# Fewer TensorE signals in a fused attention and mixture-of-experts kernel

**Profiler page.** The page is one execution under the profiler, slowest core; times in us unless marked ns, Lnnn a source line. Parts: engine busy times, 40 slices in busy tenths (PEclk is TensorE's granted clock), DMA queues, the critical chain, the costliest instruction groups (busy, mean ns, idle before and its releaser), DMA issues.

```text
span 549.1 us, 13112 instructions
## 1 busy us (share of the span) xinstructions
PE 533.8 (97%) x3884; PEld 415.6 (76%) x3884; DVE 354.2 (65%) x1171; ACT 251.2 (46%) x632; POOL 295.0 (54%) x502
## 2 busy tenths in 40 slices
PE   7999999999999999899999999999999999899997
PEld 6999999999975746365888878888788885546555
DVE  5457888888776453921356566565665664399977
ACT  4665655655644123001476766767676651010110
POOL 3100388888888888870046666666766667100000
PEclk8999999999999999799999999999999999989999
DMA  7388667675582772224156666666666643689854
GB/s 213 99 245 273 219 209 240 189 227 202 172 314 91 196 220 101 92 96 106 53 149 190 187 196 191 195 184 191 188 204 186 188 127 106 257 318 333 303 212 138
DMA packets 65956, 104.36 MB, mean 190 GB/s; under 512 B 9856, under 2 KB 52864, under 8 KB 65792
## 3 DMA queue, kind: packets, MB, share of 16 engines
q1 hardware_dynamic: 48160, 63.62, 39.4%
q0 software_dynamic: 12672, 35.14, 17.5%
q10 hardware_dynamic: 5056, 4.75, 2.6%
HBM read 59.84 MB, written 43.65 MB: 188 GB/s over the span
## 4 chain that ended last, share of the span: by engine, by line
PE 91%; DVE 3%; DMA 2%; ACT 1%; issue 1%; POOL 1%; ACTq 0%; POOLq 0%; DVEq 0%; SPq 0%
PE bank L714 18%; PE bank L707 17%; PE bank L979 13%; PE bank L1006 9%; PE bank L749 7%; PE bank L975 5%; PE bank L951 4%; PE bank L875 3%; PE bank L904 3%; PE bank L1003 3%; PE bank L890 3%; PE bank L989 2%; PE bank L759 1%; PE bank L737 1%; PE bank L848 1%; PE bank L860 1%
## 5 line engine op out<-in xcount | busy, mean ns | idle before, releaser
L486 POOL DMA_INDIRECT returned<-arena,back x136 | 131.0, 963 | 93.5 <-DVE back L1463 41.4
L450 POOL DMA_INDIRECT sent<-rows,slot x128 | 125.1, 977 | 33.8 <-issue 26.0
L714 PE MATMUL bank<-hnt,ws_gu 128*128 128x512 f32 x256 | 116.8, 611 | 0.0
L714 PEld LDWEIGHTS bank<-hnt,ws_gu 128*128 128x128 f32 x256 | 49.9, 197 | 57.6 <-issue 56.6
L979 PE MATMUL bank<-w_gu,arena 128*128 x416 | 83.6, 338 | 0.5 <-ACT arena L610 0.5
L979 PEld LDWEIGHTS bank<-w_gu,arena 128*128 128x128 f32 x416 | 65.8, 190 | 0.6 <-issue 0.6
L511 ACT ACTIVATE act_t<-bank 128x512 f32<-128x512 f32 x24 | 14.3, 597 | 105.4 <-PE bank L714 105.4
L1419 DVE TENSOR_TENSOR arena<-bank,arena 128x192 f32<-128x192 f32 x68 | 24.1, 354 | 51.7 <-ACT arena L616 51.7
L638 ACT COPY hnt<-w_gu 128x384 f32 x128 | 56.0, 513 | 0.0
L1537 DVE SCALAR_TENSOR_TENSOR resid<-arena,combine,resid 128x256 f32<-128x256 f32 x128 | 51.8, 483 | 5.9 <-DMA arena<-returned 5.9
L610 ACT COPY arena<-bank 128x512 f32<-128x512 f32 x68 | 39.2, 578 | 33.1 <-PE bank L951 31.6
(11 more groups left out here) (189 smaller groups left out, 929.8 us busy)
## 6 DMA issues: line engine op xcount, KB each, us to landing
arena<-returned SPq DMA_DIRECT2D x16, 1024.0 KB, 6.8
loaded<-sent SPq DMA_DIRECT2D x104, 132.0 KB
w_gu<-w_gate_up SPq DMA_DIRECT2D x16, 384.0 KB
sent<-rows SPq DMA_DIRECT2D x4, 1056.0 KB, 6.6
loaded<-sent SPq DMA_DIRECT2D x128, 33.0 KB
resid<-x SPq DMA_DIRECT2D x16, 256.0 KB, 6.1
att_plain<-ctx_t SPq DMA_DIRECT2D x16, 256.0 KB
att_plain<-ctx SPq DMA_DIRECT2D x16, 256.0 KB, 4.0
```

The source lines that it names most:

```text
L450: pool.indirect_dma_start(out=sent, out_offset=bass.IndirectOffsetOnAxis(ap=slot[:, 2 * b + j, k:k + 1], axis=0), in_=rows[:, u, j, :], in ...
L486: pool.indirect_dma_start(out=returned, out_offset=bass.IndirectOffsetOnAxis(ap=back[:, t:t + 1], axis=0), in_=down_e[u][:, s, :], in_offs ...
L714: last = pe.matmul(bank[:, :], ws_gu[:, c, at:at + P], hnt[:, c, 512 * g:512 * g + 512], start=(c == 0), stop=(c == DC - 1))
```

**Timings so far.**

| what | value |
|---|---|
| time, median of 3 runs (lowest to highest) | 548.49 us (545.08 to 550.42) |
| profiled execution: its own time, and its span | 550.83 us, 549.1 us |
| mean granted TensorE clock, as a share of full speed | 0.988 |
| PE (TensorE matmuls) busy | 533.8 us, 97% of the span, 3884 instructions |
| DVE (VectorE) busy | 354.2 us, 65% |
| ACT (ScalarE) busy | 251.2 us, 46% |
| POOL (GpSimd) busy | 295.0 us, 54% |
| chain that ended last, by engine | PE 91%, DVE 3%, DMA 2%, ACT 1%, issue 1%, POOL 1% |

**Reference program.**

```python
x = x + xattn(layernorm(x), ctx)        # keys and values: 64 of ctx, 64 projected from x; then wo
x = x + ffn(layernorm(x))

def ffn(x):
    probs = softmax(x @ router.T)
    topv, topi = top_k(probs, 4)        # weights normalised to a sum of 1
    routed = sum over the four of  topv * (silu(x @ w_gate[e]) * (x @ w_up[e])) @ w_down[e]
    shared = silu(x @ sw_gate) * (x @ sw_up) @ sw_down
    return routed + sigmoid(x @ sgate_w) * shared
```

**Change tried.** In an attention step TensorE gives four signals in place of twelve: after Wo (`y_psum`, as before), after K (`qk_psum`, for Q and K), after the last group of transposes (`across_psum`, for V, the probabilities' transposes and the three groups of transposes) and at the end of the step (`step_psum`, for scores, attention output, logits and positions). The probabilities' transposes move behind V. In an expert step it gives two in place of four: after the activations' transposes (`turned_psum`, also for the tile's transposes) and after down (`worked_psum`, also for gate and up). All readers wait for the joint counts. ScalarE copies the mixed weights before the transposed tile of the same step, no longer after it. GpSimd's second transfer of a pair no longer waits for `act_e_ready`.

```diff
+        def turned(pair):
+            return pair + 4
+        def worked(pair):
+            return pair + 5 if pair >= 0 else 0
 ...
                 for s in range(2):
                     t = 2 * pair + s
-                    if s == 1:
-                        wait(pool, "act_e_ready", min(pair + 6, pairs))
                     pool.indirect_dma_start(
 ...
 # ScalarE, attention step
-                    wait(act, "v_psum", b + 1)
+                    wait(act, "across_psum", n + 1)
 ...
-                    wait(act, "logits_psum", b + 1)
-                    wait(act, "pos_psum", b)
+                    wait(act, "step_psum", n)
 ...
-                    wait(act, "q_psum", n + 1)
+                    wait(act, "qk_psum", n + 1)
 ...
-                    wait(act, "probst_psum", n)
+                    wait(act, "across_psum", n + 2)
 ...
-                    wait(act, "hnt_psum", b + 1)
+                    wait(act, "across_psum", n + 2)
 ...
-                    wait(act, "ot_psum", n - 1)
+                    wait(act, "across_psum", n + 2)
 ...
 # ScalarE, expert step
                 expert_silu(pair)
+                if mixed(pair + 2):
+                    copy_gate_up(pair + 2)
                 if pair + 2 < pairs:
                     expert_gt(pair + 2)
 ...
-                if mixed(pair + 2):
-                    copy_gate_up(pair + 2)
 ...
-                wait(act, "gu_psum", pair + 1)
+                wait(act, "worked_psum", pair + 1)
 ...
 # TensorE, attention step
-                    projection(n, 0, b_q, "q_psum")
+                    projection(n, 0, b_q, None)
 ...
-                    projection(n, 1, b_k, "k_psum")
-                if there(n - 1):
-                    ...
-                    last.then_inc(S["probst_psum"], 1)
+                    projection(n, 1, b_k, "qk_psum")
 ...
-                    last.then_inc(S["v_psum"], 1)
+                if there(n - 1):
+                    ...
 ...
-                    last.then_inc(S["hnt_psum"], 1)
 ...
-                    last.then_inc(S["ot_psum"], 1)
 ...
-                    last.then_inc(S["xnt_psum"], 1)
+                if n < blocks + 4:
+                    last.then_inc(S["across_psum"], 1)
 ...
-                    last.then_inc(S["scores_psum"], 1)
 ...
-                    last.then_inc(S["o_psum"], 1)
 ...
-                    last.then_inc(S["logits_psum"], 1)
 ...
-                              start=False, stop=True).then_inc(S["pos_psum"], 1)
+                if n >= 0:
+                    last.then_inc(S["step_psum"], 1)
 ...
 # TensorE, expert step (signalled only for the first pairs)
-                    last.then_inc(S["gt_psum"], 1)
+                if signalled:
+                    last.then_inc(S["turned_psum"], 1)
 ...
-                last.then_inc(S["gu_psum"], 1)
+                if signalled:
+                    last.then_inc(S["worked_psum"], 1)
 ...
-                last.then_inc(S["act_et_psum"], 1)
+                last.then_inc(S["turned_psum"], 1)
 ...
-                last.then_inc(S["down_psum"], 1)
+                last.then_inc(S["worked_psum"], 1)
 ...
 # VectorE
-                    wait(dve, "scores_psum", b + 1)
+                    wait(dve, "step_psum", n)
 ...
-                wait(dve, "down_psum", pair + 1)
+                wait(dve, "worked_psum", worked(pair))
```

More of the change, by code:

```diff
@@ L222, in build_xattn_moe @@
             "consts", "dve_consts", "no_rows", "shared_w", "expert_w", "down_w",
-            "x_stats", "x_moments", "x_var", "rstd_ready", "xn_ready", "xnt_psum", "xnt_ready", "xnt_lo_ready",
+            "x_stats", "x_moments", "x_var", "rstd_ready", "xn_ready", "across_psum", "xnt_ready", "xnt_lo_ready",
             "w_hi_ready", "w_lo_ready",
[L225 to L230, removed]
+            "qk_psum", "qt_ready", "kt_ready", "v_ready",
+            "negmax_ready", "probs_ready", "probst_ready",
+            "o_ready", "ot_ready", "ot_lo_ready", "y_psum", "rinv_ready", "attended",
+            "h_stats_s", "h_moments_s", "h_var_s", "hn_ready", "hnt_ready",
+            "step_psum", "logits_ready", "numbered", "named_ready", "breath", "top_val_ready", "top_idx_ready",
+            "onehot_ready", "chosen_ready", "taken_ready", "pos_read", "slot_ready",
             "count_psum", "ends_psum", "table_psum", "route_dve", "route_act", "tables_ready",
-            "gt_psum", "gt_ready", "gu_psum", "gate_e_ready", "act_e_ready",
-            "act_et_psum", "act_et_ready", "down_psum", "down_ready",
+            "turned_psum", "gt_ready", "worked_psum", "gate_e_ready", "act_e_ready",
+            "act_et_ready", "down_ready",
             "gu_copied", "rounded", "dn_copied_act", "dn_copied_dve",
@@ L317, in load_ctx_t @@
             def load_ctx_t(b):
-                wait(sp, "scores_psum", b - 1)
+                wait(sp, "step_psum", b - 1)
                 sp.dma_start(ctxt_sb[b % 2], ctx_t_v[:, :, 256 * b:256 * b + 256]) \
@@ L322, in load_ctx @@
             def load_ctx(b):
-                wait(sp, "o_psum", b - 1)
+                wait(sp, "step_psum", b if b > 1 else 0)
                 sp.dma_start(values[b % 2][0:SEQ, :, :], ctx_v[:, 4 * b:4 * b + 4, :]).then_inc(ctx_in[b % 2], 16)
@@ L368, in _ @@
                                                       "region, at most its count less a tile on")
-                wait(sp, "gt_psum", pair - RING + 1)
+                wait(sp, "turned_psum", pair - RING + 1)
                 wait(sp, "back_ready", (pair - RING) // 2 + 1)
@@ L374, in _ @@
                 sp.dma_start(loaded[:, u, 1, :].bitcast(F32), sent[bass.ds(at[P // size], P), :]).then_inc(tile_in[u], 16)
-            sp.wait_ge(S["down_psum"], pairs)
+            sp.wait_ge(S["worked_psum"], worked(pairs - 1))
             for u in range(DOWNS):
@@ L556, in _ @@
                 if there(n - 2):
-                    wait(act, "o_psum", n - 1)
+                    wait(act, "step_psum", n)
                     act.copy(o_sb.rearrange("p j d -> p (j d)"), b_o[:, :]).then_inc(S["o_ready"], 1)
@@ L566, in _ @@
                 if there(n):
-                    wait(act, "k_psum", n + 1)
+                    wait(act, "qk_psum", n + 1)
                     act.copy(kt.rearrange("p c t -> p (c t)"), b_k[:, :]).then_inc(S["kt_ready"], 1)
                 if there(n - 1):
-                    wait(act, "probst_psum", n)
+                    wait(act, "across_psum", n + 2)
                     act.copy(probst.rearrange("p j q -> p (j q)"), b_p[:, 0:256]) \
@@ L590, in _ @@
                 if there(n + 1):
-                    wait(act, "v_psum", n + 1)
-                    wait(act, "xnt_psum", n + 2)
+                    wait(act, "across_psum", n + 2)
                     act.copy(xnt_hi.rearrange("p c t -> p (c t)"), b_t[:, :]).then_inc(S["xnt_ready"], 1)
@@ L607, in expert_gt @@
             def expert_gt(pair):
-                wait(act, "gu_psum", pair - 1)
-                wait(act, "gt_psum", pair + 1)
+                wait(act, "worked_psum", pair - 1)
+                wait(act, "turned_psum", pair + 1)
                 act.copy(gt[pair % 2].rearrange("p s c q -> p (s c q)"), gt_banks[pair % 2][:, :]) \
@@ L613, in expert_silu @@
             def expert_silu(pair):
-                wait(act, "act_et_psum", pair - 1)
-                wait(act, "gu_psum", pair + 1)
+                wait(act, "turned_psum", turned(pair - 2) if pair > 1 else 0)
+                wait(act, "worked_psum", pair + 1)
                 act.activation(act_e[pair % 2], gu_views[pair % 2][:, :, 0:F], ACT.Silu) \
@@ L635, in copy_gate_up @@
                     act.wait_ge(S["expert_w"], 16 * blocks)
-                wait(act, "gu_psum", pair - 1 if pair > FIRST_MIXED else 0)
+                wait(act, "worked_psum", pair - 1 if pair > FIRST_MIXED else 0)
                 for q in range(4):
@@ L645, in copy_down @@
                     act.wait_ge(S["down_w"], 16)
-                wait(act, "down_psum", pair - 1 if pair > FIRST_MIXED else 0)
+                wait(act, "worked_psum", worked(pair - 2) if pair > FIRST_MIXED else 0)
                 for q in (2, 3):
@@ L774, in projection @@
                                           "xnt_lo_ready", b + 1)
-                last.then_inc(S[name], 1)
+                if name is not None:
+                    last.then_inc(S[name], 1)
             for n in range(-1, blocks + 5):
@@ L823, in _ @@
                             lambda part, c: (w_hi[2], w_lo[2])[part][:, c, :])
-                    last.then_inc(S["v_psum"], 1)
+                if there(n - 1):
+                    wait(pe, "probs_ready", n)
+                    wait(pe, "pos_read", n - 5)
+                    wait(pe, "logits_ready", n - 4)
+                    for j in range(2):
+                        last = pe.transpose(b_p[:, P * j:P * j + P].bitcast(F32R), probs_r[:, j, :],
+                                            ident_r[:, :])
                 if 0 <= n - blocks < FB:
@@ L861, in _ @@
```

(43 more changed lines are left out.)

**Outcome.** Slower: a run takes 0.58% more time than it did.

The changed kernel takes 551.64 us (median of 33 runs, 549.53 to 554.5), the kernel before 549.13 us: a ratio of 1.0058, 95% interval 1.0043 to 1.0073. It is slower by 0.6%, about 3 us.

A forecast was written before the change was run, and what follows sets the result against it. The prediction took TensorE, busy 97% of the span, to bound the kernel where the change acts. From 548.5 us it took off 4 us for removed signals, nothing for later consumers: 544.5 us, range 535 to 552.

The forecast's parts named there:

- The gain: TensorE's stream: about 260 signals removed; half at 0.06 us each give 8 us, none gives nothing; middle taken, 4 us.
- What it had noted first: Attention, V's last two products with a signal: next group starts after 0.24 us, two plain pitches of 0.12; no cost seen.
- the 0.06 us at the transposes: Attention, four transposes behind V: 0.30 us to the next group, at most 0.06 over plain pitch, perhaps the weight load.
- the one on attention: Attention steps: ScalarE's four copies start together behind one signal, about 1 us later, covered by the Wo and Q products.
- The slower case: Attention: late copies make TensorE wait 0.5 us in each of 17 steps; 8.5 us lost, 557 us; slower by over 1%: 0.14.
- The expert stage: Expert step: silu waits for down's end, transposed tile ready at 332.60, needed at 332.87; fits with 0.27 us to spare.
- GpSimd's transfers: GpSimd's transfers end early enough either way, with or without the later signals.

**Why the prediction was wrong.**

The forecast was 544.5 us, 4 us faster; the kernel became about 3 us slower (551.64 us, ratio 1.0058).

**The main cause.** In the one step after the last attention block, where the pipeline starts to drain, ScalarE's copy of the probabilities' transposes now waits for the joint signal behind the last transposes. Its in-order stream holds a table load of 1.28 us and two silus of 1.08 us between that copy and the copy that the logits need. Before, they ran under TensorE's up products; now TensorE idles 0.51 + 1.86 us, and is granted 0.59 of its clock from 172 to 176 us, soon after. The drain of the attention pipeline, from the last scores to the last logits, takes 54.62 us in place of 50.10 us. Giving that one copy its own signal again, with everything else as changed, brought the drain to 50.45 us and the ratio to 0.9992 (0.9966 to 1.0018); making that one copy late in the kernel before, with all its signals, brought 54.24 us and 1.0041 (1.0001 to 1.0081). The Trainium skill, "ScalarE: Activation LUTs", section "What ACT_TABLE_LOAD costs", gives about 1283 ns for the load; the trace agrees with 1.28 us. The same section of the Trainium skill adds a drain of about 1380 ns to each switch to another table set; here the load starts 0.02 us after the operation before it ends, and the silu 0.01 us after the load, so none is seen.

**The gain was mis-sized.** The prediction priced half of 260 removed signals at up to 0.06 us each and took the middle, 4 us. Measured: at most 0.27 us over 15 attention steps, some 105 signals, so about 0.003 us each; and nothing over 14 expert pairs, 39.71 us in both kernels. What it had noted first, that a signal after V's products shows no gap, was the right reading; the 0.06 us at the transposes belonged to their own pace, which stayed (0.34 us for four without a signal). The Trainium skill, "TensorE: Matmul & The Clock Gate", section "The cost: per-tile semaphore tail", prices an increment at 26.3 ns where every tile of a group of packed small matmuls gives one; carried over to these groups, which is an estimate, that would be 105 x 0.0263 = 2.8 us in the attention steps, and the trace shows a tenth of it.

**The step that failed** is the one on attention: that ScalarE's four copies start together about 1 us later "with the Wo and Q products as cover". In the full steps this held: they take about 9.95 us before and 9.94 us after. But it was worked out for a full step alone. In the first step after the last block other work of ScalarE stands between those copies, and the scores, which cover the copy that the logits need, are missing. The slower case that the prediction named, 0.5 us in each of 17 steps, did not happen; one step lost 2.37 us in waits and about 1.6 us more by the clock (the next step took 12.47 us, with that copy's own signal back 10.83 us).

**The expert stage** was forecast to fit with 0.27 us to spare: the transposed tile copied that long before TensorE needs it. In most pairs it fits with 0.38 us, of which 0.14 us pass between the copy's end and the products in any case. It does not always fit in one pair of eight, where ScalarE starts its silu late: that lost 0.16 us in the profile of the changed kernel and 0.77 to 0.92 us in those of three kernels with the drain copy's signal back. Nor did it fit in the first pair with a mixed tile. The steps ahead of it have no down product and are short (2.0 us in place of 2.7), and ScalarE's four copies of weights (1.74 us) now stand ahead of the tile's copy, so TensorE waited 1.48 us for the tile, in place of 0.61 us for the mixed weights before. That step took 0.93 us more; undoing it beside the drain changed the ratio from 0.9992 to 0.9994, so nothing that the runs resolve.

**GpSimd's transfers** were forecast to make no difference. Putting GpSimd's wait back into the changed kernel left it slow (1.0072, interval 1.0049 to 1.0094), so its loss is not what was measured; taking the wait from the kernel before gave 1.0020 (0.9982 to 1.0059), which leaves a small effect open.

**What stays open.** The 4.1 us of the late copy in the drain are not 4.1 us at the end. In the profiled executions other stretches differ by as much. The routing stage took 2.7 us less in the changed kernel, which kept full clock where the kernel before was granted 0.67 and 0.50 over two stretches of 4 us; but two kernels without the late copy kept full clock there too. The expert stage, from its third to its 65th group of activations' transposes, took 2.4 to 6.6 us more than before in the four kernels where TensorE waited for tiles that SyncE had issued late, and about 1 us more in the three others, most of it in the one pair of eight. These parts change from one execution to the next, and one profile for each kernel does not say what drives SyncE's long issues (a single load took up to 0.9 us to issue in the kernel before, 1.4 to 2.1 us in the seven others, with and without GpSimd's wait).

**What to carry to other kernels.**

Price a signal by the pitch of the instructions around it before removing it: where the next one starts on the plain pitch, removing it gives nothing, and joining it with a later one only delays its readers. When signals are joined, go through the steps at the ends of a pipeline one by one, since other work fills the gaps there, and look at what else stands between the delayed operation and the next one on the same in-order engine. A slack read from one step holds for that step: look for the steps in which the engine starts late. A short wait of TensorE can cost more than half its own length again in clock: here 2.37 us of waits and about 1.6 us by the clock.

**What the runs showed of the hardware.**

- A signal from a matmul in a dense stream cost TensorE next to nothing: at most 0.27 us for some 105 of them in float32 attention steps, 0.00 us for 28 in expert pairs.
- The length of one wait did not tell whether the granted clock would drop. After waits of 0.51 and 1.86 us in the drain TensorE was granted 0.59 of its clock over 4 us; in the routing stage of the same execution it kept 1.00 after a wait of 1.88 us, and 1.00 after 2.09 us in the kernel with the drain signal and the first mixed pair put back, while the kernel before had 0.67 and 0.50 over two stretches of 4 us after a wait of 2.00 us.
- ScalarE's rows overlap: four copies of 0.51 us each span 1.74 us, and the next one starts 0.10 us before their end.
